# Later constant loads, interleaved linear projections, DMA issues on three queues and own queries by matmul in an eight-layer kernel

**Trace summary.** One profiled execution on the slowest core, in us unless ns is written; L12 is line 12 of the kernel. 1 busy time (PEld: TensorE's weight loads), 2 busy tenths in 40 slices (PEclk: granted clock), 3 DMA queues, 4 the chain that ended last, 5 costly groups with the idle time before them and its releaser, 6 DMA issues. The chain is left out here.

```text
span 362.2 us, 6303 instructions; the slowest of 8 cores (354.9 to 362.2 us)
## 1 busy us (share of the span) xinstructions
PE 328.1 (91%) x2355; PEld 177.7 (49%) x2355; DVE 211.5 (58%) x623; ACT 142.9 (39%) x285; POOL 75.5 (21%) x153
## 2 busy tenths in 40 slices
PE   5989998988998999798989996899888899989994
PEld 2545663654743333364644432246443355567872
DVE  6578634886355444657955853387673875264343
ACT  7617663132442111272124311244530377547540
POOL 7558757001100000300000010101431223110001
PEclk9999999899989999999979999599999999989998
DMA  7620009970000000071000000000003000000000
GB/s 180 176 74 3 5 3 300 316 261 0 0 0 3 0 0 0 0 256 73 5 0 0 2 0 0 1 0 2 0 15 104 14 5 4 2 2 0 0 0 14
DMA packets 8147, 16.48 MB, mean 45 GB/s; under 512 B 1374, under 2 KB 6414, under 8 KB 7605
## 3 DMA queue, kind: packets, MB, share of 16 engines
q0 software_dynamic: 1632, 11.29, 9.5%
q1 hardware_dynamic: 5235, 4.26, 4.6%
q10 hardware_dynamic: 1250, 0.53, 0.6%
HBM read 13.12 MB, written 0.13 MB: 37 GB/s over the span
## 5 line engine op out<-in xcount | busy, mean ns | idle before, releaser
L536 PE MATMUL PS<-CB 128*128 128x512 bf16 x203 | 54.2, 398 | 3.2 <-PEq L325 2.3
L524 POOL TENSOR_TENSOR small<-small 128x2 f32<-128x2 f32 (+1 forms) x22 | 15.2, 702 | 169.4 <-DVE small L501 101.4
L995 ACT ACTIVATE PR<-PS 128x512 f32<-128x512 f32 x64 | 37.5, 596 | 18.2 <-PE PS L981 11.1
L536 PEld LDWEIGHTS PS<-CB 128*128 128x128 bf16 x203 | 20.2, 101 | 24.3 <-issue 8.1
L922 DVE TENSOR_REDUCE MX<-PS 128x1 f32<-128x512 f32 x32 | 21.1, 687 | 11.8 <-PE PS L899 11.1
L1458 ACT ACTIVATE PR<-PS 128x512 f32<-128x512 f32 x23 | 13.7, 597 | 33.2 <-PE PS L1414 33.2
L915 DVE CUSTOM_DVE_ANT_0 MASKED<-PS,CB 128x256 bf16<-128x256 f32 (+1 forms) x64 | 21.1, 388 | 7.3 <-issue 3.8
L1218 DVE TENSOR_TENSOR PR<-PS,CF 128x512 f32<-128x512 f32 x32 | 20.1, 681 | 4.9 <-PE PS L1142 4.9
L1613 DVE TENSOR_TENSOR PR<-PR,PS 128x512 f32<-128x512 f32 x17 | 10.9, 684 | 17.4 <-PE PS L1548 17.4
L1592 ACT ACTIVATE PR<-PS,b1g,wall_L 128x256 f32<-128x256 f32 x34 | 16.8, 565 | 9.4 <-DVE PR L1613 8.6
L1540 PE MATMUL PS<-AT,into_L 128*128 128x256 f32 x68 | 18.7, 411 | 0.0
(11 more groups left out here) (288 smaller groups left out, 625.3 us busy)
## 6 DMA issues: line engine op xcount, KB each, us to landing
into_L<-in_inL POOLq DMA_DIRECT2D x1, 2176.0 KB, 23.0
EARLY<-in_downL POOLq DMA_DIRECT2D x1, 2176.0 KB, 12.9
EARLY<-in_inL POOLq DMA_DIRECT2D x1, 1792.0 KB, 9.6
into_L<-in_inL POOLq DMA_DIRECT2D x1, 1152.0 KB, 15.1
QK_A<-BIG SPq DMA_DIRECT2D x16, 64.0 KB
wall_L<-in_wL SPq DMA_DIRECT2D x1, 905.5 KB, 10.5
EARLY<-in_downL POOLq DMA_DIRECT2D x1, 896.0 KB, 11.9
wall_L<-in_wL POOLq DMA_DIRECT2D x1, 707.0 KB, 6.1
```

The costliest lines, as they stand in the source:

```text
L524: g.tensor_tensor(small[:, factor, ts], small[:, var, ts], small[:, 7, ts], ALU.pow).then_inc(S("norm_rstd"), 1)
L536: pe.matmul(bank(b), cb("ident"), cb("mask_k"), start=True, stop=True, skip_group_check=True)
L995: act.activation(PR[:, n % 8, :], bank(3 + n % 2), ACT.Exp, scale=SCALE).then_inc(S(a + ".exp"), 1)
```

**Starting point.**

| what | value |
|---|---|
| median of 3 runs | 370.93 us (370.87 to 371.56) |
| the profiled execution's own time | 364.17 us |
| its span, slowest core (core 3) | 362.2 us |
| spans of all cores | 354.9 to 362.2 us |
| granted TensorE clock, mean of a core | 0.958 (core 3) to 0.985 (core 0) |
| busy on core 3: PE, DVE, ACT, POOL | 328.1, 211.5, 142.9, 75.5 us |
| granted clock on core 3, 0 to 163 us in stretches | 0.96 to 1.00 |
| granted clock on core 3, 222 to 230.5 us | 0.73 |
| granted clock on core 3, 230.5 to 237 us | 0.56 |
| granted clock on cores 0, 1, 2, 6, 7, 222 to 230.5 us | 0.60 to 0.65 |
| the same cores, 230.5 to 237 us | 1.00 |

**Task.**

```python
def _L0_attn_ref(x, ...):                       # x: 4 x 512 x 128, 16 heads of 8
    xn = _ln(x, g1, b1)
    attn_out = _swa(xn, Wqkv_a, bqkv_a, Wp_a, bp_a)      # softmax over a band of 128 tokens
    ssm_out = _linattn(xn, Wqkv_s, bqkv_s, Wo_s, bo_s)   # linear attention, elu(q), elu(k)
    mixed = (attn_out + ssm_out) @ Wo + bo
    x1 = x + mixed
    h = _ln(x1, gm, bm)
    mlp = jax.nn.gelu(h @ W1 + b1m, approximate=False) @ W2 + b2m
    return x1 + mlp

def _L3_attn_ref(inputs, wq, bq, wk, bk, wv, bv, wo, bo):
    q = _split_heads(inputs @ wq + bq)
    k = _split_heads(inputs @ wk + bk)
    v = _split_heads(inputs @ wv + bv)
    logits = jnp.einsum('bhqd,bhkd->bhqk', q, k) * scale
    attn = jax.nn.softmax(logits, axis=-1)
    out = jnp.einsum('bhqk,bhkd->bhqd', attn, v)
    return out.transpose(0, 2, 1, 3).reshape(B, S, D_MODEL) @ wo + bo

x = L0_attn_x
x = x + _L0_attn_ref(_layernorm(x), ...)
x = x + _L0_ffn_ref(_layernorm(x), ...)     # 8 experts, 2 of them for each token, and a shared one
x = x + _L1_attn_ref(_layernorm(x), ...)    # gated linear attention
x = x + _L1_ffn_ref(_layernorm(x), ...)     # 16 experts, 4 of them for each token
x = x + _L2_attn_ref(_layernorm(x), ...)    # a recurrence over the tokens
x = x + _L2_ffn_ref(_layernorm(x), ...)     # 5 spiking steps
x = x + _L3_attn_ref(_layernorm(x), ...)    # full attention
x = x + _L3_ffn_ref(_layernorm(x), ...)     # 8 experts, 2 of them for each token
```

**Change tried.**

- `CF` (all but the identity) and the part of L0's weights behind those of `"s"` are loaded by SyncE after the stack DMAs of `"a"` and after the second step of maxima, no longer ahead of them.
- The projections of `"s"` run in three pieces behind the score units 3, 5 and 6 of `"a"`; ScalarE evicts the values too, around the copy of the first maxima. The keep-warm matmuls ahead of the scores go from 8 to 2 (`"a"`) and from 24 to 12 (`"f"`).
- For `"f"` the stack DMAs are issued by SyncE, GpSimd and ScalarE in all but the first stage; in `"a"` the last SyncE stage moves behind the first step of maxima.
- The own queries of L3 come from four matmuls of the normed tokens by identity matrices scaled with the core's flags, and a ScalarE copy, no longer from two VectorE operations.
- The rows of ones that the maxima multiply hold -1, so the maxima are no longer negated; GpSimd does one operation less per step of `"a"`.
- Six keep-warm matmuls end the first block, and nine instead of five begin the second. A memset of GpSimd moves from before L0's MLP to behind L0's routing.

```diff
...
@@ -260,7 +261,7 @@
     arrays["rows"] = rows.array(1, np.float32)
     at["rows"] = rows.at
     arrays["cf"], at["cf"], arrays["cb"], at["cb"] = constants()
-    arrays["ones_rows"] = bf16_bits(np.ones((3, H * L), np.float32))
+    arrays["ones_rows"] = bf16_bits(np.full((3, H * L), -1.0, np.float32))
     for n, (into, out_of) in streams.items():
         arrays["in" + n], arrays["down" + n] = into, out_of
     for n, hot in expanders().items():
...
@@ -527,7 +529,7 @@
-        WARM = {"x": 8, "n0m": 11, "n0f": 9, "n1": 13, "n1f": 10, "n2": 5, "n2f": 12, "n3": 12, "n3f": 6, "a.s1": 8, "f.s1": 24,
+        WARM = {"x": 8, "n0m": 11, "n0f": 9, "n1": 13, "n1f": 10, "n2": 9, "n2f": 12, "n3": 12, "n3f": 6, "a.s1": 2, "f.s1": 12, "last": 6,
                 "lead": 1, "s.ot": 4, "l.ot": 4, "f.ot": 2, "l.turn": 16, "g.back": 24, "spk": 2,
                 "L3.ct": 1, "L3.weights": 3}
...
@@ -642,26 +639,38 @@
                 gate_row(1)
                 values_of(1)
             else:
-                if a == "s":
-                    for i in range(2):
-                        pe.matmul(bank(6 + i), w(lay, a + ("_wq", "_wk")[i]), NTT[:, :], start=True, stop=True
-                                  ).then_inc(S("s.qk"), 1)
-                else:
-                    for hf in range(HALVES):
-                        heads(hf)
+                for hf in range(HALVES):
+                    heads(hf)
                 for hf in range(HALVES):
                     values_of(hf)
+        def tensor_qkv_s(pe, part):
+
+            if part == 0:
+                pe.wait_ge(S("wall_L0_s"), 16)
+                pe.wait_ge(S("a.v_in"), HALVES)
+            if part < 2:
+                pe.matmul(bank(5 + part), w("L0", ("s_wq", "s_wk")[part]), NTT[:, :], start=True, stop=True
+                          ).then_inc(S("s.qk"), 1)
+                return
+            pe.matmul(bank(4), row("ones"), row_by("s_bv", NT), start=True, stop=True, skip_group_check=True)
+            for t in range(NT):
+                last = pe.matmul(PS[:, 4, tile(t)], NTT[:, tile(t)], w("L0", "s_wv"), start=False, stop=True,
+                                 skip_group_check=True)
+            last.then_inc(S("s.v"), 1)
+
+        VALUES_IN = {"a": HALVES, "s": 1, "l": HALVES, "f": HALVES}
+
         def vector_v(v, a, hf):
             v.wait_ge(S(a + ".v"), hf + 1)
-            if a in ("a", "s"):
-
-                v.wait_ge(S("va_ready" if a == "a" else "v_ready"), 2)
+            if a == "a":
+
+                v.wait_ge(S("va_ready"), 2)
             v.tensor_copy(V[a][:, TPH * hf:TPH * (hf + 1), :, 0:E],
                           hbank(4 + hf).rearrange("p (t h e) -> p t h e", t=TPH, h=H)
                           ).then_inc(S(a + ".v_in"), 1)
-        def scalar_qk(act, a):
+        def scalar_qk(act, a, part=0):
             lay = LAYER[a]
             if a == "l":
                 for hf in range(HALVES):
@@ -689,12 +698,19 @@
                 act.wait_ge(S("a.p2"), both("a", 1))
                 act.wait_ge(S("s.qk"), i + 1)
                 if i == 0:
+                    act.wait_ge(S("wall_L0_s"), 16)
                     act.wait_ge(S("s.bias"), 1)
                 bias, scale = (vec[:, 2:3], SCALE) if i == 0 else (w(lay, "s_bk"), 1.0)
-                act.activation((T2, T3)[i][:, :], bank(6 + i), ACT.Exp, bias=bias, scale=scale
+                act.activation((T2, T3)[i][:, :], bank(5 + i), ACT.Exp, bias=bias, scale=scale
                                ).then_inc(S("s.e"), 1)
-                act.activation((T0, T1)[i][:, :], bank(6 + i), ACT.Relu, bias=bias, scale=scale
+                act.activation((T0, T1)[i][:, :], bank(5 + i), ACT.Relu, bias=bias, scale=scale
                                ).then_inc(S("s.relu"), 1)
+
+            def values_s():
+                act.wait_ge(S("s.v"), 1)
+                act.wait_ge(S("v_ready"), 2)
+                act.activation(V_S[:, :, :, 0:E], bank(4).rearrange("p (t h e) -> p t h e", t=NT, h=H), ACT.Copy
+                               ).then_inc(S("s.v_in"), 1)
             if a == "l":
                 for hf in range(HALVES):
...
@@ -772,13 +789,6 @@
             lay = LAYER[a]
             if a == "s":
                 v.tensor_scalar(vec[:, 2:3], w("L0", "s_bq"), SCALE, None, ALU.mult).then_inc(S("s.bias"), 1)
-            if a == "f":
-
-                wait_norm(v, "n3", 2)
-                link(v.tensor_scalar(QN[:, :], NTT[:, half(0)], OWN_IN[:, 0:1], None, ALU.mult))
-                v.scalar_tensor_tensor(out=QN[:, :], in0=NTT[:, half(1)], scalar=OWN_IN[:, 1:2], in1=QN[:, :],
-                                       op0=ALU.mult, op1=ALU.add).then_inc(S("f.own"), 1)
-
             def gated(hf):
                 hs, ts = half(hf), slice(TPH * hf, TPH * (hf + 1))
...
@@ -824,17 +831,19 @@
-        BY_SYNC, BY_OTHERS = (0, 1, 4, 5), (2, 3)
-
-
         STAGES = {"a": ((0, 0), (0, 1), (1, 0), (1, 1)), "f": ((0, 0), (1, 0), (0, 1), (1, 1))}
-
-        def stack(eng, a, stages, groups):
-
-            for hf, part in stages:
+        ISSUED_BY = {"a": {"SP": ((0, 1, 4, 5),) * 4, "POOL": ((2, 3), (2, 3), (), ()), "ACT": ((), (), (2, 3), (2, 3))},
+                     "f": {"SP": ((0, 1, 4, 5), (0, 1), (0, 1), (0, 1)), "POOL": ((2, 3),) * 4,
+                           "ACT": ((), (4, 5), (4, 5), (4, 5))}}
+
+        def stack(eng, a, by, stages=range(4)):
+
+            for stage in stages:
+                hf, part = STAGES[a][stage]
                 c, heads = half(hf), slice(HPH * part, HPH * (part + 1))
                 of = slice(HPH * E * part, HPH * E * (part + 1))
-                if a == "a" and hf == 0:
+                groups = ISSUED_BY[a][by][stage]
+                if a == "a" and hf == 0 and groups:
                     eng.wait_ge(S("zero_a"), 2)
                 for g in groups:
@@ -846,13 +855,14 @@
                     parts = all_parts(a)[of, q:3 + k + 1:3 + k - q, c]
                     if a == "f" and hf == 0:
                         to, parts = KS[a][stacked_rows(g), heads, c], parts_of(a, 1, k)[of, c]
-                    eng.dma_start(to, parts).then_inc(
-                        S(a + f".stacked{hf}{part}" + ("" if groups is BY_SYNC else "_too")), 16)
-
-        def wait_stacked(eng, a, hf, part):
-
-            eng.wait_ge(S(a + f".stacked{hf}{part}"), 16 * len(BY_SYNC))
-            eng.wait_ge(S(a + f".stacked{hf}{part}_too"), 16 * len(BY_OTHERS))
+                    eng.dma_start(to, parts).then_inc(S(a + f".stacked{hf}{part}_{by}"), 16)
+
+        def wait_stacked(eng, a, stage):
+
+            hf, part = STAGES[a][stage]
+            for by, groups in ISSUED_BY[a].items():
+                if groups[stage]:
+                    eng.wait_ge(S(a + f".stacked{hf}{part}_{by}"), 16 * len(groups[stage]))
...
@@ -919,7 +928,7 @@
                                                   accum_out=MX[:, step % 2, 2 * u + j:2 * u + j + 1])
                 last.then_inc(S(a + ".max"), 1)
             else:
-                v.tensor_reduce(MX[:, step % 2, u:u + 1], bank(n % 3), AX.X, ALU.max, negate=True
+                v.tensor_reduce(MX[:, step % 2, u:u + 1], bank(n % 3), AX.X, ALU.max
                                 ).then_inc(S(a + ".max"), 1)
         def gpsimd_max(g, a, chain):
@@ -932,9 +941,6 @@
                     g.wait_ge(S(a + ".m_turned"), step - 1)
                 m, left = MX[:, step % 2, 0:n], MXR[:, step % 2, 0:n]
                 out = [MP[:, step % 2, n * i:n * (i + 1)] for i in range(3)]
-                if a == "a":
-                    chain(g.tensor_scalar(left, m, -1.0, None, ALU.mult))
-                    m = left
                 chain(g.tensor_copy(out[0], m))
                 chain(g.tensor_tensor(left, m, out[0], ALU.subtract))
                 chain(g.tensor_copy(out[1], left))
...
@@ -1040,6 +1044,8 @@
                 turn = one // UNITS - 1 if one % UNITS == TURN[a] and one >= UNITS and one // UNITS <= STEPS else None
                 yield s, (one if one < ALL_UNITS else None), turn
+        LINEAR_COMES = (3, 5, 6)
+
         def tensor_softmax(pe, a):
             pe.wait_ge(S("cb_in"), 16)
             pe.wait_ge(S("ones_in"), 16)
@@ -1055,18 +1061,18 @@
                     pe.wait_ge(S(a + ".v_in"), HALVES)
                     if a == "a":
-                        pe.wait_ge(S("s.v_in"), HALVES)
+                        pe.wait_ge(S("s.v_in"), VALUES_IN["s"])
+                        pe.wait_ge(S("s.relu"), 2)
                 if one in HEADS_COME[a]:
-                    for hf, part in HEADS_COME[a][one]:
-                        wait_stacked(pe, a, hf, part)
-                if a == "a" and turn == 0:
-
-                    pe.wait_ge(S("s.relu"), 2)
+                    for stage in HEADS_COME[a][one]:
+                        wait_stacked(pe, a, stage)
                 if s < 0:
                     keep_warm(pe, "lead", 3)
                 if one is not None:
                     score_1(pe, a, one)
```

(90 more changed lines are left out.)

**Effect.** Slower: a run takes 1.0% more time than it did.

| what | before | changed |
|---|---|---|
| median of 22 runs each, interleaved | 364.1 us | 365.8 us |
| ratio changed / before, 95% interval | | 1.0101 (1.007 to 1.0132) |
| spans of the profiled execution | 354.9 to 362.2 us | 358.3 to 364.0 us |
| median of the 8 spans | 356.6 us | 360.0 us |

The change makes the kernel 1.0% slower, about 3.7 us on 364.1 us. The ratio is larger than that of the two medians, because in some runs one die ran at a lower granted clock, and the ratio leaves those runs out. The forecast of 369.6 us stood on a before of 370.93 us, so it was a forecast of 0.9965, on the wrong side of 1.

The account below looks back on a forecast made before the run. It took stack landings to bound L0's start, TensorE's lowered clock the block border, and stack issues L3. Terms +0.8, -1.8 and -0.3 us sum to -1.3 us, giving 369.6 us; range 367.2 to 372.0 us.

Parts of the forecast that it names:

- L0's start: Start of L0: stacks limit, the turn stays near 23.4 us, the later fourth stage delays second maxima; +0.8 us.
- the block border: Before L2's projections: kept warm, TensorE runs eight passes in 3.96 instead of 6.42 us; -1.8 us booked.
- L3: L3's stacks: two fewer SyncE issues save 1.5 us, four matmuls delay the first issue about 1.3 us; -0.3 us.
- strongest case for a slower kernel: Border and L0: half-clock warm-ups delay L2 1.5 us, constants stall third maxima 1.5 us; near 372.5 us; slower 0.27.
- case for a slower kernel in which they delay L2: Block border: nine warm-ups run at half clock and delay L2 by 1.5 us; slower overall had chance 0.27.

Follow-up runs that it names:

- The L0 part alone: Kernel before with only late constants, interleaved linear projections, later fourth stack stage, sign and other L0 edits; median span 361.7 us against 356.9 us before.

**Why the prediction was wrong.**

The prediction booked +0.8 us for L0's start, -1.8 us for the block border and -0.3 us for L3, and came to 0.4% faster. The kernel became 1.0% slower, ratio 1.0101 (1.007 to 1.0132). On the before of 370.93 us that the prediction used this is 374.7 us, above its range (367.2 to 372.0 us) and above its strongest case for a slower kernel (372.5 us, which lay outside the range itself).

The step that failed is the first term: L0's start was put at +0.8 us and cost 4.9 us. Inside it, moving the linear projections was put at nothing, because the second stack was taken to land at 18.3 us; it was usable at 20.68 us, and the move cost 2.9 to 3.3 us. The late constants were put at nothing ("may add a little") and cost 1.5 to 2.2 us. The 0.8 us were for the later fourth stack stage, which cost 0.4 us at most.

**Main cause.** L0's banded softmax goes over its scores twice: a first pass for the maxima, which TensorE transposes (the turn) and a DMA writes as rows, and a second pass for the exponentials. By the last second-pass score the changed kernel is 4.9 us behind (60.0 against 55.1 us, medians over the 8 cores of one execution each). Two parts of the change make that delay, and they nearly add up. With the linear projections put back ahead of the scores that moment came at 56.7 us, with the constants put back ahead of the stacks at 57.8 us, with both at 54.7 us. The L0 part alone, without the rest of the change, left the cores whose mean granted clock was above 0.96 at 361.7 us against 356.9 us before.

**The interleaved projections, 2.9 to 3.3 us.** The prediction let the stacks set the pace, put 5.1 us of scores and projections behind the landing of the second stack, and so had the turn near 23.4 us, about where the kernel before has it:

```profile
23.09 0.23 PE L950 MATMUL PS<-CB,MP 128*24 128x128 bf16 x1 [0.62 <-POOL MP L941]
```

The stacks do set the pace, and the work behind the landing was nearly right (4.5 us, from 20.68 to 25.15 us). But the second stack landed 2.4 us later than booked, and so the turn came at 25.15 us. With the projections put back ahead of the scores the second stack lands as late (20.84 us), but the turn follows 1.9 us behind it, at 22.76 us. Up to the landing of the first stack at 16.6 us TensorE has nothing else to do; the projections ran mostly in that time before and cost next to nothing (with them ahead again, and all else as changed, the second pass begins at 25.2 us, with the kernel before at 25.5 us). The first scores came 1.9 us earlier, as the prediction expected (18.9 to 17.0 us), and that was worth nothing, because the next ones wait for the second stack.

One other wait could be suspected: in the changed kernel TensorE also waits 1.0 us on every core for ScalarE's eviction of the values, just ahead of the second pass. On core 3 it lies inside the wait for the rows of the first maxima, which were used 2.0 us after their issue in both kernels (25.70 to 27.70 us, before 23.65 to 25.66 us), so it costs next to nothing there. No run changed it alone.

**The estimate of the landing.** The prediction had the eighth SyncE issue out at 16.3 us, took 2 us to land and let the second stage begin at 18.3 us. It began at 20.68 us. Of the 2.4 us some 0.6 us are the issues, of which twelve took 10.45 us, 0.87 us each and not 0.80 us, and the rest is the landing. SyncE's landings are not in the trace, but those of GpSimd's stack DMAs of the same size are, 3.9 us in the median before (3.7 us after):

```profile
QK_A<-BIG POOLq DMA_DIRECT2D x4, 64.0 KB, 3.9
```

That row was there and was not used. The Trainium skill, DMA: Bandwidth & Descriptors, section Anatomy of one DMA — SWDGE (gpsimd) path, gives a fit of about 2.0 us plus the bytes divided by 436e3 for a DMA that GpSimd issues; for 64 KB that makes an estimate of 2.15 us. These DMAs of small packets, with others in flight, take longer here, and the measurement decides.

**The late constants, 1.5 to 2.2 us.** The prediction said that they may add a little; only its strongest case for a slower kernel had them at 1.5 us. The second pass grew from 29.7 to 31.5 us, and with the constants early it took 30.0 us; its last score came 2.2 us earlier, and 2.0 us earlier where the projections stood ahead too (56.7 to 54.7 us). SyncE's queue and TensorE's wait for the third rows of maxima, core 3 of the changed kernel:

```profile
30.18 0.46 SPq L1825 DMA_DIRECT2D CF<-in_cf  x1
...
30.69 0.42 SPq L1826 DMA_DIRECT2D wall_L<-in_wL  x1
...
32.68 5.23 SPq L970 DMA_DIRECT2D QK_A<-MR  x2
...
35.79 0.39 PE L982 MATMUL PS<-CB 128*128 128x512 bf16 x1 [0.88 <-DMA QK_A<-MR]
```

And what the DMAs of core 0 moved from 26 to 40 us, in 40 slices, with the size and the time to landing of the two loads:

```profile
GB/s 0 0 0 0 18 0 64 121 57 176 54 127 53 136 15 10 0 0 9 9 103 206 403 392 436 309 342 407 375 285 26 0 0 0 0 0 0 0 0 0
...
wall_L<-in_wL SPq DMA_DIRECT2D x1, 712.5 KB, 6.2
CF<-in_cf SPq DMA_DIRECT2D x1, 410.5 KB, 4.4
```

The 6 KB of rows are issued 2 us behind 1.1 MB on the same queue and are used 3.1 us after their issue, where the rows of the second maxima (issued at 29.37 us, used at 31.37 us) took 2.0 us. On core 0 TensorE waits 2.0 us at one stretch. By the Trainium skill, DMA: Bandwidth & Descriptors, section Queues, rings and completion order, each DMA engine consumes the descriptors of a queue in ring order. The trace fits that: the wait of 2.0 us for these rows went away when the constants stood ahead of the stacks. It would fit as well if the rows only shared the DMA engines with 1.1 MB in flight (up to 436 GB/s in the row above); no run issued the rows and the constants on different queues, so which of the two it is stays open.

What late loading was to give did not exist: with the constants ahead of them the stacks let the first scores run at 16.6 us, and with the constants behind them at 17.0 us.

**The half clock at the start.** On core 0 TensorE idles 3.42 us ahead of the first scores, and from 17 to 20 us the granted clock is 0.50 (the lower level, 1.2 GHz). Sixteen warm-ups instead of two kept it at 1.00 and moved the start of the second pass by 0.4 us and its end by 0.7 us only. It is not the main cause.

**The block border.** The forecast was -1.8 us, from L2's eight projection passes at full clock. That step was nearly right: seven of the 8 cores took 5.1 to 6.4 us for them before and six of 8 take 3.65 us now, medians of 4.6 and 3.1 us from the start of the first to that of the last. The warm-ups alone gave the same 3.1 us, and the nine of them end before the norm is ready (2.10 us at full clock, then a wait for VectorE), so the case for a slower kernel in which they delay L2 did not happen. With the warm-ups alone L3's first scores come 1.8 us earlier (272.3 against 274.0 us). How much of it reaches the end is open: the spans are 0.4 us shorter, within their spread.

**L3.** The forecast was -0.3 us. From L2's first MLP projection to L3's first scores it is 29.9 us before and 29.6 us after, and then 7.0 and 7.3 us to the second pass. The first interval is shorter by the 0.3 us booked; the second takes 7.6 to 8.0 us on four cores, on which scores run at half clock (0.63 instead of 0.38 us each) after 2.7 to 3.2 us of idle time. By these two executions the change in L3 is worth about nothing; no run changed it alone.

**A part that is only seen, not tested.** From the last second-pass score of L3 to the end the changed kernel takes 49.0 us instead of 47.9 us. The first 20 passes of L3's experts take 6.25 us on five cores of the changed kernel and 4.69 us on the others; before, two cores had 6.25 us. On core 0, before and after:

```profile
314.94 4.69 PE L1540 MATMUL PS<-AT,into_L 128*128 128x256 f32 x20
```

```profile
320.04 6.25 PE L1552 MATMUL PS<-AT,into_L 128*128 128x256 f32 x20
```

Nothing in that code changed. With the border warm-ups alone two of the six cores with a mean granted clock above 0.96 take 6.25 us, about as many as before, so the warmer border alone does not explain it. What moved the half clock there is open.

**What to carry to other kernels.**

Before you take work off the front of a stage, ask what that stage waits for: work that runs while a DMA is on its way is free, and behind the landing it is not. An earlier first step is worth nothing when the second one waits for the same source. And do not put a large load on a queue that also carries small transfers of the critical path, unless it is far ahead of them; here 1.1 MB in front of 6 KB cost 1.5 to 2.2 us, and early on the same load cost nothing that the traces show. Take the time from issue to landing from a row of the same transfer in your own trace.

**What was unexpected of the hardware.**

- In the changed kernel seven of the 8 cores idled 2.9 to 3.4 us ahead of L0's scores and had a granted clock of 0.50 to 0.60 from 17 to 20 us; core 7 idled 2.19 us and kept 1.00. Ahead of L3's scores core 3 idled 3.21 us and ran the first of them at half clock.
- After their waits of 2.0 and 1.9 us for rows of maxima, cores 0 and 5 ran the next masks of the second pass in 0.61 instead of 0.38 us each. The six cores with shorter waits (1.5 us at most) kept 0.38 us. So a wait in the middle of a dense stage cost these two more than its own length: their second pass took 33.5 us, the others' 30.8 to 31.7 us.
- With the constants early, on core 0, the last load (712.5 KB) was issued at 3.05 us and landed 9.0 us later, near 12 us, while the first stack issues had begun at about 10 us on the same queue. The first scores still ran no later (16.6 us) than with the constants out of the way (17.0 us, medians over the 8 cores).
